# Attention's maximum units dealt by a table, GpSimd's mask ahead of its output jobs, and the batch loops written out on three engines

**Trace summary.** One profiled execution on the slowest core, in us unless ns is written; L12 is line 12 of the kernel. 1 busy time (PEld: TensorE's weight loads), 2 busy tenths in 40 slices (PEclk: granted clock), 3 DMA queues, 4 the chain that ended last, 5 costly groups with the idle time before them and its releaser, 6 DMA issues. The chain is left out here.

```text
span 1409.8 us, 26281 instructions
## 1 busy us (share of the span) xinstructions
PE 1124.4 (80%) x7809; PEld 834.2 (59%) x7809; DVE 817.6 (58%) x2044; ACT 654.0 (46%) x1111; POOL 586.1 (42%) x675
## 2 busy tenths in 40 slices
PE   5956299998999899999983443099999999999910
PEld 3523255555555555555541433099999999999910
DVE  5626166665666566666622975055555555555567
ACT  2620055554555455555564543044444444444444
POOL 4204055555555355555574577412222222222227
PEclk9977599999999999999997555589999999999965
DMA  4953133343344434443223514342344142341173
GB/s 153 375 217 122 45 136 128 130 141 132 135 143 144 145 127 144 143 144 126 91 91 122 198 67 134 95 157 84 129 168 168 45 168 91 122 168 46 45 253 119
DMA packets 93853, 190.07 MB, mean 135 GB/s; under 512 B 27604, under 2 KB 58596, under 8 KB 85508
## 3 DMA queue, kind: packets, MB, share of 16 engines
q1 hardware_dynamic: 82912, 163.09, 32.7%
q0 software_dynamic: 7680, 22.09, 4.6%
q10 hardware_dynamic: 3176, 3.84, 0.9%
HBM read 109.44 MB, written 79.02 MB: 134 GB/s over the span
## 5 line engine op out<-in xcount | busy, mean ns | idle before, releaser
L775 ACT ACTIVATE att_pt<-att_ps_s 128x1024 f32<-128x1024 f32 (+3 forms) x384 | 305.4, 813 | 250.8 <-PE att_ps_s L690 248.3
L805 DVE TENSOR_REDUCE att_pm<-att_ps_m 128x1 f32<-128x512 f32 (+1 forms) x512 | 298.5, 649 | 125.4 <-PE att_ps_m L657 115.5
L1513 ACT ACTIVATE moe_hf<-moe_ps_h,moe_b 128x256 f32<-128x256 f32 x288 | 136.9, 475 | 222.9 <-PE moe_ps_h L1469 216.2
L653 PE MATMUL att_ps_m<-att_k,att_q 128*128 128x512 f32 (+3 forms) x576 | 202.6, 409 | 39.4 <-DMA att_v<-vs 31.8
L603 POOL TENSOR_SCALAR_AFFINE_SELECT att_pt<-att_pt 128x512 f32<-128x512 f32 x128 | 80.7, 636 | 293.9 <-ACT att_pt L775 293.9
L690 PE MATMUL att_ps_s<-att_q,att_k 128*128 128x512 f32 (+3 forms) x576 | 169.3, 378 | 12.3 <-ACT att_pt L775 6.3
L653 PEld LDWEIGHTS att_ps_m<-att_k,att_q 128*128 128x128 f32 x576 | 114.5, 202 | 81.1 <-DVE att_pm L805 44.1
L1422 POOL DMA_INDIRECT ys<-moe_o,moe_home x72 | 74.0, 1028 | 186.3 <-DVE moe_o L1552 173.3
L690 PEld LDWEIGHTS att_ps_s<-att_q,att_k 128*128 128x128 f32 x576 | 92.0, 191 | 64.0 <-issue 30.8
L1546 DVE TENSOR_TENSOR moe_hTl<-moe_hf,moe_hTh 128x256 fp32r<-128x256 f32 x288 | 123.9, 430 | 10.0 <-DVE moe_hTh L1544 0.2
L657 PE MATMUL att_ps_m<-keep_future,keep_identb 128*128 128x128 bf16 x512 | 118.4, 238 | 0.0
(11 more groups left out here) (196 smaller groups left out, 2587.4 us busy)
## 6 DMA issues: line engine op xcount, KB each, us to landing
att_raw<-in_w SPq DMA_DIRECT2D x16, 1024.0 KB, 5.4
ws<-att_raw_hi SPq DMA_DIRECT2D x16, 1024.0 KB, 5.0
ws<-att_raw SPq DMA_DIRECT2D x16, 1024.0 KB, 6.8
moe_rows<-xs SPq DMA_DIRECT2D x38, 258.0 KB, 2.7
weights_w_0h<-ws SPq DMA_DIRECT2D x8, 1024.0 KB
weights_w_0l<-ws SPq DMA_DIRECT2D x8, 1024.0 KB
att_q<-qs SPq DMA_DIRECT2D x44, 128.0 KB
att_k<-ks SPq DMA_DIRECT2D x44, 128.0 KB
```

What stands on the lines that cost most here:

```text
L653: ins = pe.matmul(out[:, end:end + keys], qg[slot][:, h // 2, i * P:(i + 1) * P], kg[slot][:, h, k0:k0 + keys], start=True, stop=not diag)
L775: act.activation(pt[:, blk % NPT, 2 * p:2 * p + 2, off:CH], ps_s[k % 2][:, :, off:CH], ACT.Exp, scale=HS ** -0.5).then_inc(ex_done, 1)
L805: return dve.tensor_reduce(pm[:, g % 2, place, h:h + 1], src, AX.X, ALU.max)
L1513: act.activation(hf[:, f % NHB], ps_h[f % NHB][:], ACT.Relu, bias=b1[r][:, f:f + 1]).then_inc(hf_done, 1)
```

**Old kernel.**

| what | value |
|---|---|
| median of three runs (lowest to highest) | 1412.35 us (1411.36 to 1413.26) |
| profiled execution: its own time, its span | 1411.45 us, 1409.8 us |
| busy share of the span: PE, DVE, ACT, GpSimd | 80%, 58%, 46%, 42% |
| attention's last output transpose starts at | 756.9 us |
| mean granted TensorE clock over the program | 0.889 |
| PE busy and granted clock, 310 to 320 us | 94%, 1.00 |
| PE busy and granted clock, 330 to 340 us | 98%, 0.84 |
| PE busy and granted clock, 470 to 480 us | 67%, 0.82 |
| PE busy and granted clock, 480 to 490 us | 98%, 0.84 |
| PE busy and granted clock, 620 to 630 us | 92%, 1.00 |

**Task.**

```python
q = (x @ W_dq.T @ W_uq.T).reshape(B, T, nh, hs).transpose(0, 2, 1, 3)
q_lat = jnp.einsum('bhtd,hdl->bhtl', q, k_eff)
attn = jnp.einsum('bhtl,bsl->bhts', q_lat, c_kv) / math.sqrt(hs)
attn = jnp.where(causal_mask[None, None], -jnp.inf, attn)
attn = jax.nn.softmax(attn, axis=-1)
ctx = jnp.einsum('bhts,bsl->bhtl', attn, c_kv)
y = jnp.einsum('bhtl,hld->bhtd', ctx, v_eff).transpose(0, 2, 1, 3).reshape(B, T, C)
...
x = x + _layernorm(attention(_layernorm(x)))
x = x + _layernorm(mixture_of_experts(_layernorm(x)))   # 8 experts, 2 per row
```

**Modification.**

- The number of units behind each step comes from a fixed table of pairs: the first number stands right behind the step's scores, the second behind the values, where the step has any. No step has more than two in a row, except step 9, which has one ahead of the values and three behind.
- The output jobs move from steps 5 and 13 to 7 and 15, and the turn of the maxima from 16 to 17. GpSimd clears a diagonal square ahead of an output job of the same step instead of behind it.
- In a unit whose pieces are all diagonal squares (two units in a group), one bf16 matmul of 512 columns writes the mask to all four squares first, and the four score matmuls add to it. Before, each of the four was followed by a mask matmul of 128 columns.
- On PE, ACT and DVE the four batches are written out. The last two value blocks of a batch are no longer multiplied at its end, but behind step 1 of the next batch, as it was between groups already.

```diff
+DEALT = ((1, 0), (1, 2), (1, 0), (2, 0), (2, 0), (1, 0), (2, 0), (0, 0), (2, 0), (1, 3), (1, 0), (2, 0),
+         (2, 0), (2, 0), (0, 0), (2, 0), (2, 0), (1, 0), (1, 0), (1, 0), (2, 0), (1, 1), (0, 0), (2, 0))
...
+    work = iter([("unit", 1, m) for m in range(HALF, NU)] + [("unit", 2, m) for m in range(HALF)])
+    out = []
+    for k, (early, late) in enumerate(DEALT):
+        extra = {7: [("out", 0, 0)], 15: [("out", 0, 1)], 17: [("turn", 1, 0), ("turn", 1, 1)]}.get(k, [])
+        out.append((list(islice(work, early)) + extra, list(islice(work, late))))
...
+                            if k % 2 == 1 and k // 2 in DIAG:
+                                clear(b, g, k // 2)
                             for what, n in step:
                                 if what[0] == "out":
                                     divide(b, g, what[2], n)
-                            if k % 2 == 1 and k // 2 in DIAG:
-                                clear(b, g, k // 2)
...
+                    whole = all(keys == P and k0 == i * P for i, k0, keys, _ in pieces_of)
+                    if whole:
+                        pe.matmul(out[:, 0:squares * P].rearrange("p (s k) -> p s k", k=P), identb[:],
+                                  future[:].unsqueeze(1).to_broadcast([P, squares, P]), start=True, stop=False)
...
                             scores(b, g, k)
-                            jobs(b, g, steps[k])
+                            jobs(b, g, steps[k][:steps[k].early])
                             if k % 4 == 1:
                                 for blk in (k // 2 - 2, k // 2 - 1):
                                     if blk >= 0:
                                         values(b, g, blk)
-                                    elif g > 0:
+                                    elif b + g > 0:
                                         values(b, g - 1, NB + blk)
-                    for blk in (NB - 2, NB - 1):
-                        values(b, NG - 1, blk)
-
-                with pe.Fori(0, B - 1) as b:
+                            jobs(b, g, steps[k][steps[k].early:])
+
+                for b in range(B):
                     body(b)
-                body(B - 1)
+                for blk in (NB - 2, NB - 1):
+                    values(B - 1, NG - 1, blk)
...
-                with act.Fori(0, B - 1) as b:
+                for b in range(B):
                     body(b)
-                body(B - 1)
...
-                with dve.Fori(0, B - 1) as b:
+                for b in range(B):
                     body(b)
-                body(B - 1)
```

More of the change, by code:

```diff
@@ L2 @@
 from contextlib import ExitStack
+from itertools import islice
 import numpy as np
@@ L414, in unit_keys @@
     return len(heads) * sum(keys for _, _, keys, _ in pieces)
[L417 to L423, removed]
+DEALT = ((1, 0), (1, 2), (1, 0), (2, 0), (2, 0), (1, 0), (2, 0), (0, 0), (2, 0), (1, 3), (1, 0), (2, 0),
+         (2, 0), (2, 0), (0, 0), (2, 0), (2, 0), (1, 0), (1, 0), (1, 0), (2, 0), (1, 1), (0, 0), (2, 0))
+assert sum(map(sum, DEALT)) == NU
 def bank_jobs():
[L430 to L446, removed]
-    return out
+    work = iter([("unit", 1, m) for m in range(HALF, NU)] + [("unit", 2, m) for m in range(HALF)])
[3 more added lines that the diff above has]
+        out.append((list(islice(work, early)) + extra, list(islice(work, late))))
+    return out
+class Step(list):
+    early = 0
 AFTER = bank_jobs()
-JOBS = sum(len(x) for x in AFTER)
+JOBS = sum(len(x) + len(y) for x, y in AFTER)
 assert JOBS % NBK == 0 and NB % NPT == 0
@@ L509, in numbered @@
                 for k in range(NS):
-                    here = [j for j in AFTER[k] if ahead(b, g, j[1])]
-                    steps.append([(j, n + i) for i, j in enumerate(here)])
-                    n += len(here)
+                    early, late = ([j for j in part if ahead(b, g, j[1])] for part in AFTER[k])
+                    steps.append(Step((j, n + i) for i, j in enumerate(early + late)))
+                    steps[-1].early = len(early)
+                    n += len(steps[-1])
                 out.append(steps)
@@ L648, in unit @@
                         pe.wait_ge(loaded[slot], at(b, g // NSL * NSL, LOADS, NSL * LOADS + ONES))
[L649 to L657, removed]
+                    pieces_of = [(i, k0, keys, h) for i, k0, keys, _ in pieces for h in heads]
+                    squares = len(pieces_of)
+                    whole = all(keys == P and k0 == i * P for i, k0, keys, _ in pieces_of)
+                    if whole:
+                        pe.matmul(out[:, 0:squares * P].rearrange("p (s k) -> p s k", k=P), identb[:],
+                                  future[:].unsqueeze(1).to_broadcast([P, squares, P]), start=True, stop=False)
+                    for n, (i, k0, keys, h) in enumerate(pieces_of):
+                        diag = k0 + keys == (i + 1) * P and not whole
+                        end = (n + 1) * keys
+                        ins = pe.matmul(out[:, end - keys:end], qg[slot][:, h // 2, i * P:(i + 1) * P],
+                                        kg[slot][:, h, k0:k0 + keys], start=not whole,
+                                        stop=not diag and (not whole or n == squares - 1))
+                        if diag:
+                            ins = pe.matmul(out[:, end - P:end], identb[:], future[:], start=False, stop=True)
                     return ins
```

**Effect.** Run time went down by 1.7%.

The changed kernel takes 1389.32 us (median of four runs, 1386.43 to 1391.74), the kernel before 1411.86 us beside it. That is 22.5 us faster by the medians. The ratio is 0.983, with an interval of 0.981 to 0.984, which makes 24 us. A gain of 44 us was forecast, and the median lies 1.3 us above the upper end of the forecast range. Attention's last output transpose starts at 733.4 us instead of 756.9 us, so the gain is made inside attention and comes through nearly whole: the profiled spans differ by 20.9 us.

A forecast was written before the change was run, and what follows sets the result against it. The prediction took PE to bound attention. From 1412 us it took 36 us for the dealing and 11 us for the loop turns, and added 2.5 us for the whole units: about 1368 us, between 1350 and 1388.

The forecast's parts named there:

- The loop turns: Batch loop of attention: two turns costing 4 to 6 us each, plus about 1 us into the fourth batch; 11 us gained.
- The even dealing: Units between nearly all scores in attention cut PE's waits for DVE and ACT: 2.4 us in each of 15 groups, 36 us.
- The whole units' price: Units of four diagonal squares with one 512-column mask: 0.08 us more each, times 32 units, 2.5 us of cost.
- the sentence that PE bounds attention: In attention PE is 94 to 100% busy and sets the time, though part is matmuls paced by others.
- The rival in the prediction: In attention, late scores, mutual waits and code loading cost 2 us more in 15 groups: 1431 us; chance of slower 0.05.

**Why the prediction had the direction and half the gain.**

44 us were forecast (1368 us, between 1350 and 1388) and 22.5 us came by the medians (1389.3 us), 24 us by the ratio. The main cause of the measured outcome: the change made PE's part of a group 2.4 us shorter than with the loops written out alone (33.4 against 35.8 us), but all groups except the first few and the last ones kept an average of 36.1 us, because the transfers that a group needs (its queries and keys, the rows of maxima, the expert weights) form a cycle of about that length, much of it at a DMA share of 0.13. With the loads of queries and keys cut to an eighth the changed kernel took 1359.3 us, and with the same bytes loaded in pieces of 16 rows 1333.5 us; both had periods of 33.4 us. With the same cut but the old deal the time did not move (1396.9 against 1396.3 us). So some 27 us by the ratios (0.983 against 0.963) and 30 us by the medians were won and given back.

- **The loop turns, 11 us: right in mechanism, a little small.** The prediction priced two turns of the batch loop at 4 to 6 us each, from the idle PE and the lower clock behind them. Writing out the loops alone gave 14 us (1396.3 us). The turns are the 11 us; a further 0.3 us in each of the other periods was not foreseen.
- **The even dealing, 36 us less 2.5 us for the whole units: right in size for PE, and wrong as a gain.** It was read from the old waits for DVE (3.7 us a group) and for ACT (1.5 us), of which somewhat less than half, 2.4 us, was counted (the group, put at 36.4 us, is 36.1 us long by ACT's copies). With the way free PE's period fell by just 2.4 us against the loops written out alone. Part of that hit is luck: the share of a half was a guess, and a new wait for DVE of 0.9 us a group, described below, is inside the 2.4 us. With the loads out of the way deal, whole units and GpSimd's order gave 37.5 us together. In the kernel as changed they gave 7 us by the medians and 10 us by the ratios (0.983 against 0.990 with the loops written out alone).
- **The whole units' price, 0.08 us each: the wrong sign.** The mask of all four squares and the four score matmuls took 0.61 us from the first matmul to the next scores (405.47 to 406.08 us in one unit), against 0.66 us before. At 32 units this is under 2 us of gain in place of 2.5 us of cost, little in the sum.
- **The step that failed** is the sentence that PE bounds attention, taken to hold after the change too: the sum gave PE's whole gain to the time. Nothing in it looked at the other chain of the same length. On SP and the DMA engines, a group's loads take some 26 us (396 to 422 us in one group), most of it on two of 16 engines, then the rows of the maxima land, then the weights' stores and fetch take about 8 us, and the next loads start. Before the change the rows were issued at 425.93 us and needed at 437.2 us, a room of 11.3 us, in which the four issues took 3.67 us; after it they are issued from 417.03 us on, the issues take 5.64 us, and the rows are needed at 424.0 us, a room of 7.0 us. The smaller room alone is not the cause: with the turn of the maxima three steps earlier the four issues took 7.45 us, and the time fell by 2 to 5 us only.
- **The rival in the prediction** (a slower kernel, with scores late, ACT and DVE waiting, code loading, 1431 us) did not come about. The scores of a group's first step were late, but by a transfer.
- **The loss is more than the waits.** PE's idle time for the rows is 16.9 us; the periods together are 28.6 us longer than with the loads cut (493.8 against 465.2 us from the second to the last copy of the maxima). The other 11.7 us are a busier PE: over this stretch it was busy for 462.7 us against 451.0 us, with the same 3160 matmuls, at a mean granted clock of 0.98 against 1.00. Around one wait of 1.45 us for the rows the granted clock was 0.83 over 10 us, with the 2 us from 426 us on at 1.2 GHz in full. An estimate from these means, 2% of 493.8 us, is about 10 us for the clock.
- **DVE's slow instructions are real but hidden.** Moving the first three units of the next-but-one group from steps 12, 14 and 15 to steps 11 and 12 put DVE's work on the maxima beside GpSimd's weight splitting, and one instruction grew from 0.19 to 1.8 us. PE then waited 0.9 us for DVE in 14 groups, 12.8 us in all. With the splitting cut short these waits vanished and the time fell by 3 to 6 us only, as the wait for the rows rose from 16.9 to 28.8 us. With the loads in pieces of 16 rows PE still waited 12.7 us for DVE; what the time would win without that was not tried.

Two edits that seem to treat the symptom help little or not at all, and this is how the cause was told apart: with the turn three steps earlier the kernel took 1383.9 us and the rows waited longer in the queue; with the rows issued by ACT it took 1410.1 us, as they wait at the DMA engines whichever engine issues them.

The Trainium skill has the rule behind the two engines. DMA: Bandwidth & Descriptors, section "Why a DMA increments its semaphore by 16 and not by 1", says that a transfer is spread over the largest number of engines, up to 16, that divides the outermost dimension of both sides, and that a hardware-issued one takes the lowest-numbered of them. Half of the loads of queries and keys have a source of 2 x 16 rows, and by that rule run on two engines, as do the rows of the maxima behind them. The trace agrees on the number: a DMA share of 0.12 to 0.13 in the changed kernel, and 0.96 to 1.07 with an outer dimension of 16. Which two engines they were no run here shows.

**What to carry to other kernels.**

When a change makes the bounding engine faster, look for the next chain of nearly the same length before the gain is booked: here the rows issued only 11.3 us ahead of their use, their four issues stretched from 2.7 to 3.67 us, and the DMA share of 0.13 in the stretch around them both stood in the trace of the kernel before. A low DMA share that goes on for many microseconds need not be an idle DMA; here it was transfers on few engines, and loads with an outer dimension of 16 in place of two ended it. And a wait that does not go away when its producer is made earlier, as here, points to a queue.

**What the hardware showed.**

- Transfers with an outer dimension of two ran at 53 GB/s at a DMA share of 0.13, and held back transfers behind them. Rows issued by ACT did not escape either: PE could use them only when a stretch at a share of 0.10 to 0.12 ended, 4.7 us after the end of their last issue. The same bytes with an outer dimension of 16 kept the share near 1 at 164 to 170 GB/s while they were issued. This was worth 56 us on the changed kernel (1389.3 to 1333.5 us), more than the change itself; some 29 us of it lie ahead of the first copy of the maxima, which came at 143.7 instead of 172.5 us.
- DVE's tensor_scalar and tensor_tensor on operands in SBUF waited for GpSimd's subtraction to end (1.82 us instead of 0.19 us, ending 0.05 us after it), while its reductions out of PSUM kept their 0.68 us. The Trainium skill, SBUF — State Buffer, section "SBUF: two separate sides", calls this an exclusive lock on a pair of ports that the two engines share, which a DVE instruction in a two-port mode or with two inputs in SBUF needs. The trace agrees: with GpSimd's subtraction cut to 16 columns the median of the tensor_scalar was 0.18 us again.
- PE was 94% busy at a granted clock of 1.00 from 360 to 420 us. After the idle 1.45 us that end at 425.48 us the granted clock was 0.50 from 426 to 428 us and 0.71 from 428 to 430 us, with PE busy throughout. In the kernel with the loads well shaped the granted clock stayed at 1.00 in the same windows.
